# Expert outputs stored with four rows of a partition side by side, and separate row numbers for scatter and gather

## The edit

A group's four tile rows of a partition now lie side by side in `yg`: row t*128 + p of a group moves to row 4*p + t. The store writes 128 pieces of 2 KB in place of 512 pieces of 512 B; its bytes are the same. The scatter goes by the old row numbers, now in a buffer of its own for each of two blocks (`idx_x`); the gather goes by new ones, which VectorE works out behind the old ones with seven more instructions a route (16 routes in all).

```diff
-ROUND128 = 2.0 ** 30
+ROUND128, ROUND512 = 2.0 ** 30, 2.0 ** 32
...
-    yg_store = yg.rearrange("(g t p) d -> g p t d", p=P, t=XG)
+    yg_store = yg.rearrange("(g p t) d -> g p (t d)", p=P, t=XG)
...
+        idx_x = sb("idx_x", [P, 2, TILES * TOPK], I32)
+        place32 = sb("place32", [P, 3, TILES * TOPK])
...
-                        sp.dma_start(yg_store[i - XAHEAD], ye[:, g % YST, :].rearrange("p (t d) -> p t d", t=XG)
+                        sp.dma_start(yg_store[i - XAHEAD], ye[:, g % YST, :]
                                      ).then_inc(y_stored[g % YST], 16)
...
-                        nc.gpsimd.indirect_dma_start(xg, bass.IndirectOffsetOnAxis(idx_all[:, b, c:c + 1], 0),
+                        nc.gpsimd.indirect_dma_start(xg, bass.IndirectOffsetOnAxis(idx_x[:, b % 2, c:c + 1], 0),
                                                      xrow[:, b % 2, t, :], None).then_inc(scattered[b % 2], 16)
...
-                nc.vector.tensor_scalar(idx_all[:, b, :].rearrange("p (t k) -> p t k", t=TILES), s8[:], 1.0, None,
-                                        ALU.subtract).then_inc(index_ready, 1)
+                s32 = s8[:, :, :].rearrange("p t k -> p (t k)")
+                nc.vector.tensor_scalar(idx_x[:, b % 2, :], s32, 1.0, None, ALU.subtract).then_inc(index_ready, 1)
+
+                tile, group, row = [place32[:, n, :] for n in range(3)]
+                nc.vector.tensor_scalar(tile, s32, 63.5, None, ALU.add)
+                nc.vector.tensor_scalar(group, s32, 255.5, None, ALU.add)
+                settle(nc.vector.tensor_scalar(row, s32, 4.0, 1.0, ALU.mult, ALU.subtract))
+                nc.vector.tensor_scalar(tile, tile, ROUND128, ROUND128, ALU.add, ALU.subtract)
+                settle(nc.vector.tensor_scalar(group, group, ROUND512, ROUND512, ALU.add, ALU.subtract))
+                settle(nc.vector.scalar_tensor_tensor(out=row, in0=tile, scalar=-511.0 / 128, in1=row, op0=ALU.mult, op1=ALU.add))
+                settle(nc.vector.scalar_tensor_tensor(out=idx_all[:, b, :], in0=group, scalar=127.0 / 128, in1=row,
+                                                      op0=ALU.mult, op1=ALU.add))
```

## What the kernel has to compute

```python
def moe(x):                                  # x: 4096 tokens x 128
    probs = sigmoid(x @ router_w.T + bias)   # 160 experts
    top_w, top_idx = top_k(probs, 8)
    top_w = top_w / (sum(top_w) + 1e-9) * 2.5
    routed = sum over the 8 experts e of a token: top_w * (w_down[e] @ silu(w_gate[e] @ x))
    return routed + w_down_shared @ silu(w_gate_shared @ x)

x = x + 0.5 * moe(layernorm(x))
x = x + attention0(layernorm(x))             # 16 heads, decay by distance
x = x + 0.5 * moe(layernorm(x))
x = x + 0.5 * ffn1(layernorm(x))
x = x + attention1(layernorm(x))             # windows of 32
x = x + 0.5 * ffn1(layernorm(x))
```

## Where the time went without the edit

| | |
|---|---|
| time, median of 3 | 2606.07 us (2603.27 to 2613.38) |
| profiled execution: its time / its span | 2606.46 / 2604.7 us |
| busy over the span | PE 64%, DVE 63%, ACT 47%, POOL 40% |
| chain that ended last | PE 38%, DVE 24%, issue 16%, POOL 13%, ACT 7%, DMA 1% |
| expert loop, 430 to 640 us | 87 groups, so 2.4 us each; ACT busy 192.1, DVE 191.6 us of 210 |
| DMA queue q1 in that stretch | 109.8% of 16 engines' time, 220 GB/s |
| mean granted TensorE clock | 0.813 |

### Its profile

One profiled execution on the slowest core, in us unless ns is written; L12 is line 12 of the kernel. 1 busy time (PEld: TensorE's weight loads), 2 busy tenths in 40 slices (PEclk: granted clock), 3 DMA queues, 4 the chain that ended last, 5 costly groups with the idle time before them and its releaser, 6 DMA issues.

```text
span 2604.7 us, 48336 instructions
## 1 busy us (share of the span) xinstructions
PE 1677.3 (64%) x16306; PEld 1065.8 (41%) x16306; DVE 1634.8 (63%) x5099; ACT 1231.3 (47%) x2217; POOL 1036.1 (40%) x1041
## 2 busy tenths in 40 slices
PE   1212115777189887887998237773448888888886
PEld 1111114555134444444554135552225555555554
DVE  5787856878345768668666748773445556555443
ACT  1211115888135544544554048883215556565554
POOL 4777771000666566666134620004664324420000
PEclk9655558999569888888998579997558889898898
DMA  9533219999211111111000169994111101100000
GB/s 376 218 114 127 87 48 175 222 210 216 73 43 45 36 42 44 47 46 45 15 27 33 45 136 218 216 213 125 43 47 31 26 24 33 33 19 6 6 6 9
DMA packets 381003, 229.46 MB, mean 88 GB/s; under 512 B 240736, under 2 KB 355552, under 8 KB 379104
## 3 DMA queue, kind: packets, MB, share of 16 engines
q1 hardware_dynamic: 348000, 159.19, 25.8%
q0 software_dynamic: 32768, 67.17, 8.8%
HBM read 54.29 MB, written 117.44 MB: 66 GB/s over the span
## 4 chain that ended last, share of the span: by engine, by line
PE 38%; DVE 24%; issue 16%; POOL 13%; ACT 7%; DMA 1%; DVEq 0%; SPq 0%; ACTq 0%; POOLq 0%
POOL xg L504 12%; PE bank L654 4%; PE bank L685 3%; DVE nmax L1426 3%; PE two_k L775 3%; PE bank L814 3%; DVE rarea L1284 3%; PE two_q L743 3%; PE two_k L627 2%; PE bank L892 2%; PE bank L904 2%; DVE arena L1359 2%; PE two_q L751 2%; PE two_k L787 2%; POOL yk L521 2%
## 5 line engine op out<-in xcount | busy, mean ns | idle before, releaser
L521 POOL DMA_INDIRECT yk<-yg,idx_all x512 | 491.9, 961 | 696.0 <-DVE xs_all L1392 282.6
L504 POOL DMA_INDIRECT xg<-rarea,idx_all x512 | 527.9, 1031 | 328.0 <-DVE idx_all L1277 174.6
L1426 DVE TENSOR_REDUCE nmax<-two_q 128x4 f32<-128x1024 f32 (+1 forms) x256 | 261.6, 1022 | 261.1 <-PE two_q L751 258.5
L1088 ACT ACTIVATE arena<-two_k 128x1024 f32<-128x1024 f32 (+1 forms) x256 | 220.9, 863 | 259.9 <-PE two_k L793 258.5
L1332 DVE TENSOR_REDUCE arena<-two_k 128x256 f32<-128x512 f32 x208 | 143.7, 691 | 166.8 <-PE two_k L629 166.5
L545 PE MATMUL bank<-con,xn 128*128 128x128 f32 x128 | 28.7, 365 | 314.5 <-ACT xn L964 258.5
L964 ACT ACTIVATE xn<-xs_all,ln 128x128 f32<-128x128 f32 x128 | 52.6, 482 | 282.7 <-DVE ln L1195 282.7
L627 PE MATMUL two_k<-wg,arena 128*128 x832 | 124.7, 231 | 76.7 <-DMA arena<-xg 75.1
L1284 DVE SCALAR_TENSOR_TENSOR rarea<-rarea,s 128x160 bf16<-128x160 f32 x512 | 166.5, 381 | 3.8
L654 PE MATMUL bank<-wd,arena 128*128 x1664 | 135.4, 222 | 49.7 <-DVE arena L1359 33.9
L775 PE MATMUL two_k<-con,alphaI 128*128 128x256 f16 x1024 | 155.4, 302 | 4.5 <-ACT arena L1088 4.5
(11 more groups left out here) (171 smaller groups left out, 4029.3 us busy)
## 6 DMA issues: line engine op xcount, KB each, us to landing
yg<-arena SPq DMA_DIRECT2D x208, 256.0 KB, 3.1
xg<-yk SPq DMA_DIRECT2D x52, 512.0 KB, 11.6
arena<-wdown SPq DMA_DIRECT2D x8, 1280.0 KB, 7.2
xg<-rarea,idx_all POOLq DMA_INDIRECT x512
yk<-yg,idx_all POOLq DMA_INDIRECT x512
arena<-wgate SPq DMA_DIRECT2D x4, 1280.0 KB, 15.0
arena<-xg SPq DMA_TRANSPOSE x208, 3.7
xs_all<-x SPq DMA_DIRECT2D x8, 256.0 KB, 8.6
```

Source lines behind the costliest of these rows:

```text
L504: nc.gpsimd.indirect_dma_start(xg, bass.IndirectOffsetOnAxis(idx_all[:, b, c:c + 1], 0), xrow[:, b % 2, t, :], None).then_inc(scattered[b ...
L521: nc.gpsimd.indirect_dma_start(yk[:, n % YBUF, k, :], None, yg, bass.IndirectOffsetOnAxis(idx_all[:, s, c:c + 1], 0)).then_inc(gathered[n ...
L1088: nc.scalar.activation(pbuf[:, i:i + 2, 0:COLS[a]], two_k[:, :, 0:COLS[a]], ACT.Exp).then_inc(exp_done, 1)
L1426: nc.vector.tensor_reduce(nmax[:, k % 2, c:c + 64].rearrange("p (j c) -> p j c", j=2)[:, :, 0:QT], two_q[:, :, :].rearrange("p j (t k) -> ...
```

## Forecast, written ahead of the run

The prediction took the expert loop to be bound by a ring of compute engines, not the store. Store end -1 us, first routing about 0 and attention 0 +4 us summed to +3 us: 2609 us, between 2592 and 2618.

## Timing with the edit

New time over old: 1.0085, so slower.

The changed kernel took 2626.20 us (2621.68 to 2632.41, 7 runs) against 2603.17 us (2597.55 to 2613.38, 7 runs) of the kernel before: a ratio of 1.0085, 95% interval 1.0064 to 1.0106, so it is slower by about 22 us. The profiled execution took 2621.68 us with a span of 2619.8 us; it is the fastest of the seven, so that its trace holds 15 us of the loss.

What follows compares the result with a forecast made beforehand.

Steps and rivals of the forecast that it cites:

- The larger pieces save little in the loop, 1 us at its end: Expert loop: fewer, larger store pieces save little inside; the last store lands perhaps 0.5 us sooner, twice: -1 us.
- ScalarE and VectorE are each busy for 2.2 us of a group's 2.4: Expert loop: both engines are busy for 2.2 us of a 2.4 us group, so compute engines, not the store, bound it.
- 1.1 us a route: VectorE's price for the new instructions: three at 0.10 and four at 0.20 us, 17.6 us in 16 routes.
- The first routing hides it, about 0: First routing: the new work stands behind the scatter's numbers and VectorE has some slack, so it costs about 0.
- The scatters set the pace: First routing: GpSimd's scatters, 1.03 us each and 0.3 between them, are the limit, leaving VectorE some slack.
- In attention 0 half of it hides, +4 us: Attention 0: VectorE waits for TensorE before its maxima, so half of 8 x 1.1 = 8.8 us hides: +4 us.
- The strongest way to the other side: Expert loop: a cheaper store frees TensorE's "issue" time, about 40 us, to 2570 us; chance 0.18 of over 0.5% faster.

## Looking back

### Why the prediction was wrong

The forecast was 2609 us (2592 to 2618), and no measurable change as the likeliest case. The kernel took 2626 us, 22 us more than the kernel before, where the forecast had added 3.

**The main cause** is the seven small VectorE instructions that renumber the rows (a set), once in each of the eight routes that lie between the steps of attention 0. With the whole change kept, but these instructions run once for all blocks behind the last route's scatter numbers, the loss fell from 0.85% to 0.08% (-0.12 to 0.28%). With them only there, and of the rest of the change only the two new buffers, the kernel was 0.81% slower than before (0.52 to 1.10%); the two buffers alone, unused, made it 0.38% slower (0.18 to 0.58%), so that this 0.81% is not the instructions' alone. The stage took 854 to 858 us in five traces without the instructions and 866 to 870 in five with one set a route, 11 us more in the mean. That is half of the 22 us; where the rest goes is open, as told below.

**"The larger pieces save little in the loop, 1 us at its end"** was right in direction and smaller still. ScalarE waited for a store's buffer for 0.5 us before and 0.4 after; the last copy to the first gather took 3.11 us before and 2.95 after, and after the second loop 5.6 both times. A DMA queue that is 110% busy by its packets did not become a gain when its packets grew: the queue fell to 98.9% between 430 and 640 us, and the loop was no shorter. With the larger pieces alone the kernel was 0.20% slower (0.07 to 0.34%), not faster.

**"ScalarE and VectorE are each busy for 2.2 us of a group's 2.4"** was misread. The 192.1 and 191.6 us behind it are sums of the instructions' durations, and these overlap. ScalarE was busy for 176.8 and VectorE for 169.5 of the 210 us, 2.0 and 1.9 us a group. The sum did not use this; the gain of 40 us of its way to the other side did.

**"1.1 us a route"** was close: 1.16 us in attention 0, and in the first routing 1.37 us in five routes of eight. The page "VectorE: DVE Perf Modes" of the Trainium skill ("The TRN2 errata — SBUF-src ops pay a fixed extra latency per instruction") says that such an instruction pays a fixed latency whatever its width. The traces agree: the first of the seven took 0.17 us for 32 numbers in the changed kernel and 0.28 us for 256 in the one that runs them once.

**"The first routing hides it, about 0"** was nearly right in its size: 356.1 to 356.3 us from its first to its last scatter in four traces with the sets there, 353.8 to 354.2 in seven without, so 2.3 us. "The scatters set the pace" holds no longer with the sets: they used up VectorE's slack, GpSimd waited for the last block's numbers for 0.8 us, and its share of the chain there fell from 77 to 19%.

**"In attention 0 half of it hides, +4 us"** is the step that failed. VectorE's waits for TensorE there were read as slack that takes in half of the new work. The stage grew by 9.2 us in the changed kernel's trace and by 8 to 12 in four others with one set a route; eight sets of 1.16 us are 9.3 us. Nothing of it was seen to hide. From the first gather to the last route's numbers, in the kernel before (who waited for whom: us, times, longest):

```profile
DVE nmax L1426 <- PE two_q L751: 126.6, 72, 4.6
DVE rden L1437 <- PE bank L826: 68.3, 40, 3.3
PE two_q L743 <- DVE nmax L1426: 64.4, 34, 3.6
```

and in the changed kernel:

```profile
DVE nmax L1438 <- PE two_q L753: 128.2, 73, 4.6
DVE rden L1449 <- PE bank L828: 67.7, 40, 3.1
PE two_q L745 <- DVE nmax L1438: 57.6, 30, 3.2
```

VectorE's two waits stayed as long as they were, though it had 8.4 us more to do. The third row of each shows the other half of the ring: TensorE in turn waits for VectorE's maxima, so a later VectorE can make TensorE, and then what VectorE waits for, later too. The cleanest case is the kernel whose sets stand behind the block's weights, with TensorE busy for 621.2 us against 622.4 before. There the two waits of VectorE over the whole stage were 126.4 and 67.1 us, as before, and the stage was 7.9 us longer:

```profile
DVE nmax L1439 <- PE two_q L753: 126.4, 72, 4.6
DVE rden L1450 <- PE bank L828: 67.1, 40, 3.1
```

In the changed kernel set and clock can't be parted. With the sets at its place, ahead of the weights, TensorE was at 1.2 instead of 2.4 GHz for 354 to 355 us of the stage instead of 304 to 322, and busy for 630 us instead of 612 to 622, while its idle time stayed (235.4 us before, 237.0 after). The forecast had no term for a slower TensorE. The page "TensorE: Matmul & The Clock Gate" of the Trainium skill ("HAM oscillation — how this bites in real kernels") says that long enough waits in TensorE's work drop its clock; these traces don't show that this is what happened here, as the time at 1.2 GHz rose with hardly more idle time. Nor does the price grow with the amount: two sets a route gave 872.4 us and 343 us at 1.2 GHz, so the second 8.6 us of VectorE cost only 2.6, in one trace of a stage that scatters by 4.

**The strongest way to the other side** (full DMA engines slow TensorE's unexplained "issue" time, and a cheaper store frees it, down to 2570 us) did not come. The wait it named moved, but upward: 29.4 and 33.5 us in two traces of the unchanged kernel, 39.5 in the changed one and 39.4 to 44.3 in the eight other altered ones. The forecast had no loss in the loops at all. The two expert loops took 242 to 247 us in two traces of the unchanged kernel and 247 to 253 in all nine altered ones.

**What stays open** is why these loops lengthen, and with it about half of the loss. Larger pieces alone did it (251 us), and so did two unused buffers alone, without one changed instruction (251 us, the kernel 0.38% slower). With both, the changed kernel's trace has 248 and 247 us, and putting the buffers behind all others brought nothing back. In us, attention 0 and the first routing account for 11.5 of the changed kernel's 22; the ratios of the four other kernels with one set a route leave 5 to 17 us beyond these stages. The loops are the likeliest place, 3 to 9 us each in the traces, but one trace a kernel can't settle it, and the kernel with the seven instructions run once for all blocks, whose loops were long as well (250 and 249 us), lost only 2 us by its ratio. In two of the four, the buffers behind all others and the sets behind the weights, the last stage (second gather to the end) was long too: 817 and 819 us, against 809 to 815 in the nine other traces.

### What to carry to other kernels

Ask of a wait whether the engine that it waits for was itself waiting for the first one a moment earlier. In such a ring of two engines don't book idle time as slack: here 9.3 us of small instructions made the stage 8 to 12 us longer, though a second portion of them cost less. What helped was to gather the small instructions and to run them once, behind the last route's numbers, 7 in place of 56. And look whether anyone waits for a transfer before its cost is booked as a gain: here ScalarE waited 0.5 us for a store, and larger pieces gained nothing. Last, give an alteration that ought to cost nothing a run of its own; two unused buffers cost 0.38% here.

### What the runs showed of the hardware

TensorE reads each group's expert numbers into registers from `etab`, once between its gate matmuls and its turns and once between these and its down matmuls. Every one of the "issue" waits ahead of the turns holds such a read (430 to 640 us): 20.8 of the 29.4 us in the kernel before, 29.0 of the 39.5 in the changed one. The instructions on `etab` (count, then ns min/median/max), in the kernel before, and in the one with nothing but the two unused buffers:

```profile
L613 PEldq TENSOR_LOAD <-etab x416: 325/333/779, 371.8 to 1783.8; - x139
```

```profile
L615 PEldq TENSOR_LOAD <-etab x416: 325/342/1009, 371.5 to 1796.6; - x139
```

The shortest reads are the same, the long ones are longer. Within the loops a read took 413 to 432 ns in the mean in the two traces of the unchanged kernel and 435 to 464 ns in the nine altered ones. That goes with the loops' length; that it causes it was not tried. The page "DMA: Bandwidth & Descriptors" of the Trainium skill ("Latency and other measured facts") gives a `tensor_load` a floor of about 600 ns. The shortest of these loads took 325 ns in the trace, and for them that decides.

The same VectorE instruction on 32 numbers (L1286 of the changed kernel) took 0.20 us in all eight sets of attention 0 and 0.42 us in five of the eight of the first routing, where GpSimd was issuing one scatter behind the other; in the three others it took 0.18 to 0.22 us. The runs don't isolate why.
